# Overflow branches ahead of the expert loop, mask loads tied to expert progress, and unread matmuls at four places

## The diff under test

Mask e from 13 on now waits for `max(e - 17, (e - 13) * 4 // 3)` finished experts, and for the last of the first six gathers instead of the second. The overflow branch of every engine is moved ahead of the expert loop and works with the last mask buffer and row buffer 5, so that the sixth gather comes after it. The end of the loop is now the end of each program. TensorE gets matmuls whose results nothing reads: 48 transposes at the start, 2 before each output projection of the last drain from the third on, 4 and then 3 times 1 before the turns of the last norm, and 14 before the first rows.

```diff
+def mask_due(e, ready):
+    return (e - ready) * 4 // 3
...
+        OV = ROW_BUFS - 1
...
             def load_mask(e):
-                if e >= n_masks:
-                    sp.wait_ge(y_done, e - n_masks + 1)
+                due = max(e - n_masks + 1, mask_due(e, n_masks - len(free[3])))
+                if due > 0:
+                    sp.wait_ge(y_done, due)
                 sp.dma_start(mask[e % n_masks][:, :], masks[e]).then_inc(mask_in[e % n_masks], 16)
...
             sp.wait_ge(late_stored, 32)
-            sp.wait_ge(row_landed[1], 16)
-            load_masks(len(free[3]))
-            load_masks(E - n_masks)
             sp.wait_ge(route, COUNTED)
             with sp.If(sp.value_load(overflow_i[0:1, 0:1], min_val=0, max_val=1) > 0):
...
+            sp.wait_ge(row_landed[ROW_BUFS - 1], 16)
+            load_masks(E - loaded[0])
...
                     elif kind == "out":
+                        if h == HEADS and n > 1:
+                            spin(score_ps[:, 1, 512:1024], 2)
                         project_out(i, h - 1, n)
...
                     elif kind == "r2":
+                        if NT <= n < NT + 4:
+                            spin(ctx_ps[:, 1, :], 4 if n == NT else 1)
                         turn_normed(i, n)
...
             pe.wait_ge(ident_in_place, 16)
+            for _ in range(48):
+                nc.tensor.transpose(score_ps[:, 1, 0:P], ident[:, :], ident[:, :])
             pe.wait_ge(ones_set, 1)
+            def spin(dst, n):
+                for _ in range(n):
+                    mm(dst.rearrange("p (a n) -> p a n", a=4), ones_bf[:, :],
+                       ones_bf[:, :].rearrange("p (a n) -> p a n", a=1).to_broadcast([P, 4, P]), start=True, stop=True)
...
                 if e > 1:
                     pe.wait_ge(rows_copied, e - 1)
-                else:
-                    pe.wait_ge(route, COUNTED)
...
             pe.wait_ge(bank_read, EMPTIED[JOB[(HEADS, "rk", 2)]])
+            spin(work[:, 1, :], 14)
+            pe.wait_ge(route, COUNTED)
+            with pe.If(pe.value_load(overflow_i[0:1, 0:1], min_val=0, max_val=1) > 0):
...
             turn_rows(0)
             for e in range(E):
...
-            for e in range(ROW_BUFS):
+            for e in range(OV):
                 gather(e)
-            for e in range(E):
...
             pool.wait_ge(route, COUNTED)
             with pool.If(pool.value_load(overflow_i[0:1, 0:1], min_val=0, max_val=1) > 0):
...
+            gather(OV)
+            for e in range(E):
+                j = e % Y_BUFS
+                pool.wait_ge(y_added, e + 1)
+                p.indirect_dma_start(out_rows, ...).then_inc(y_out[j], 16)
+                if e + ROW_BUFS < E:
+                    gather(e + ROW_BUFS)
+            for j in range(Y_BUFS):
+                pool.wait_ge(y_out[j], 16 * (E // Y_BUFS))
```

More of the change, by code:

```diff
@@ L458, in _ @@
             sp.wait_ge(late_stored, 32)
-            sp.wait_ge(row_landed[1], 16)
-            load_masks(len(free[3]))
-            load_masks(E - n_masks)
             sp.wait_ge(route, COUNTED)
             with sp.If(sp.value_load(overflow_i[0:1, 0:1], min_val=0, max_val=1) > 0):
-                sp.wait_ge(y_added, E)
                 with sp.Fori(0, TILES) as t:
                     sp.wait_ge(ov_stored, t * E + 1)
-                    sp.dma_start(row_in[0][:, :], rows_d[bass.ds(t * P, P)]).then_inc(ov_rows, 16)
+                    sp.dma_start(row_in[OV][:, :], rows_d[bass.ds(t * P, P)]).then_inc(ov_rows, 16)
                     with sp.Fori(0, E) as e:
                         sp.wait_ge(ov_stored, t * E + e + 1)
-                        sp.dma_start(mask[0][:, :], masks[bass.ds(e, 1)].rearrange("a p n -> (a p) n")
+                        sp.dma_start(mask[-1][:, :], masks[bass.ds(e, 1)].rearrange("a p n -> (a p) n")
                                      ).then_inc(ov_mask, 16)
+                sp.wait_ge(ov_stored, TILES * E + 1)
+            sp.wait_ge(row_landed[ROW_BUFS - 1], 16)
+            load_masks(E - loaded[0])
         @block.tensor
@@ L703, in _ @@
             pe.wait_ge(bank_read, EMPTIED[JOB[(HEADS, "rk", 2)]])
+            spin(work[:, 1, :], 14)
+            pe.wait_ge(route, COUNTED)
+            with pe.If(pe.value_load(overflow_i[0:1, 0:1], min_val=0, max_val=1) > 0):
+                with pe.Fori(0, TILES) as t:
+                    pe.wait_ge(ov_rows, t * 16 + 16)
+                    turn(ctx_ps[:, 0, :], row_in[OV][:, 0:D]).then_inc(ov_turned, 1)
+                    pe.wait_ge(ov_copied, t + 1)
+                    pe.sem_inc(waited_pe, 1)
+                    with pe.Fori(0, E) as e:
+                        pe.wait_ge(ov_weighted, t * E + e + 1)
+                        for c in range(DC):
+                            last = mm(work[:, 0, :], row_t[:, 0, c * P:(c + 1) * P], mask[-1][:, c * D:(c + 1) * D],
+                                      start=c == 0, stop=c == DC - 1)
+                        last.then_inc(ov_y, 1)
+                pe.wait_ge(ov_idx, TILES * E * 3)
             turn_rows(0)
@@ L708, in _ @@
                 multiply(e)
[L710 to L722, removed]
         @block.scalar
@@ L903, in keep_rows @@
                 f(row_t[:, e % 2, :], ctx_ps[:, e % 2, :], ACT.Copy).then_inc(rows_copied, 1)
-            for e in range(E):
-                keep_rows(e)
             act.wait_ge(route, COUNTED)
             with act.If(act.value_load(overflow_i[0:1, 0:1], min_val=0, max_val=1) > 0):
-                act.wait_ge(y_done, E)
                 with act.Fori(0, TILES) as t:
@@ L912, in _ @@
                     f(row_t[:, 0, :], ctx_ps[:, 0, :], ACT.Copy).then_inc(ov_copied, 1)
+            for e in range(E):
+                keep_rows(e)
         @block.vector
@@ L1263, in add_y @@
                                        in1=row_in[i][:, D:ROW], op0=ALU.mult, op1=ALU.add).then_inc(y_added, 1)
[L1265 to L1271, removed]
             with dve.If(dve.value_load(overflow_i[0:1, 0:1], min_val=0, max_val=1) > 0):
-                for j in range(Y_BUFS):
-                    dve.wait_ge(y_out[j], 16 * (E // Y_BUFS))
                 with dve.Fori(0, TILES) as t:
@@ L1280, in _ @@
                         dve.wait_ge(ov_mask, t * (16 * E) + e * 16 + 16)
-                        v.tensor_tensor(mask[0][:, :], mask[0][:, :], weight_ps, ALU.mult).then_inc(ov_weighted, 1)
+                        v.tensor_tensor(mask[-1][:, :], mask[-1][:, :], weight_ps, ALU.mult).then_inc(ov_weighted, 1)
                         v.tensor_scalar(odd[:, :], lowest[:, bass.ds(t, 1)], expert_ids[:, bass.ds(e, 1)],
@@ L1289, in _ @@
                         v.scalar_tensor_tensor(out=y[0][:, :], in0=work[:, 0, :], scalar=gate[:, bass.ds(t, 1)],
-                                               in1=row_in[0][:, D:ROW], op0=ALU.mult, op1=ALU.add).then_inc(ov_idx, 1)
+                                               in1=row_in[OV][:, D:ROW], op0=ALU.mult, op1=ALU.add).then_inc(ov_idx, 1)
+                dve.wait_ge(ov_stored, TILES * E + 1)
+            ahead = 3
+            for e in range(ahead):
+                apply_mask(e)
+            for e in range(E):
+                if e + ahead < E:
+                    apply_mask(e + ahead)
+                add_y(e)
         @block.gpsimd
@@ L1489, in _ @@
                         pool.sem_inc(ov_stored, 1)
+            gather(OV)
+            for e in range(E):
+                j = e % Y_BUFS
+                pool.wait_ge(y_added, e + 1)
+                p.indirect_dma_start(out_rows, bass.IndirectOffsetOnAxis(ap=slot_token[:, e:e + 1], axis=0), y[j][:, :],
+                                     None, bounds_check=B * T - 1, oob_is_err=False).then_inc(y_out[j], 16)
+                if e + ROW_BUFS < E:
+                    gather(e + ROW_BUFS)
+            for j in range(Y_BUFS):
+                pool.wait_ge(y_out[j], 16 * (E // Y_BUFS))
 STEPS_0 = [4 + 4 + 1 + 4, 26]
```

## What the kernel has to compute

```
x = x + attention(layernorm(x))           # 16 heads of 128, 4 key/value groups, rotary, ALiBi, tanh cap, causal
n = layernorm(x)                          # 2048 tokens of 512
p = softmax(n @ router_w.T)               # 32 experts
w_q = clip(round(weight / 0.5), -1, 1) * scale[:, None]
for e in range(32):                       # every token goes to its best expert alone
    y = n @ (w_q * masks[e]).T            # masks[e]: 512 x 512
    out = where(argmax(p) == e, y * max(p), out)
x = x + out
```

## Where the time went without the edit

| what | before |
|---|---|
| time, median of 3 | 1218.87 us (1217.4 to 1220.48) |
| the profiled execution, its time | 1219.42 us |
| the profiled execution, its span | 1217.5 us |
| PE busy | 1124.3 us (92%) |
| DVE busy | 939.2 us (77%) |
| granted TensorE clock, mean | 0.974 |
| granted TensorE clock, 0 to 30 us | 0.94 |
| granted TensorE clock, 1040 to 1050 us | 0.76 |
| PE waits for gathered rows, 1062 to 1207 us | 17.3 us in 10 waits, longest 5.6 |

### Its profile

One profiled execution on the slowest core, in us unless ns is written; L12 is line 12 of the kernel. 1 busy time (PEld: TensorE's weight loads), 2 busy tenths in 40 slices (PEclk: granted clock), 3 DMA queues, 4 the chain that ended last, 5 costly groups with the idle time before them and its releaser, 6 DMA issues. The chain is left out here.

```text
span 1217.5 us, 15824 instructions
## 1 busy us (share of the span) xinstructions
PE 1124.3 (92%) x5551; PEld 895.1 (74%) x5551; DVE 939.2 (77%) x1250; ACT 646.8 (53%) x833; POOL 829.2 (68%) x839
## 2 busy tenths in 40 slices
PE   4979999999999998989999999999999988697996
PEld 3868888888888887788888888888787776343443
DVE  7667888885888996758888888688886688775672
ACT  3366566664665666545666666556666653310110
POOL 3397887785878885587888888677876563143452
PEclk9989999999999998899999999999999999889999
DMA  5020001011011000000210001001001108799851
GB/s 207 19 87 18 27 18 27 18 26 36 10 26 27 18 18 18 18 27 18 94 27 18 27 18 35 21 15 26 27 19 34 53 9 363 284 392 417 314 170 46
DMA packets 31181, 93.53 MB, mean 77 GB/s; under 512 B 4839, under 2 KB 5351, under 8 KB 26864
## 3 DMA queue, kind: packets, MB, share of 16 engines
q1 hardware_dynamic: 22736, 67.28, 15.8%
q0 software_dynamic: 7168, 20.98, 5.0%
q10 hardware_dynamic: 1200, 4.26, 0.9%
HBM read 79.92 MB, written 17.30 MB: 80 GB/s over the span
## 5 line engine op out<-in xcount | busy, mean ns | idle before, releaser
L1350 POOL TENSOR_TENSOR psums<-psums,probs 128x512 f32<-128x512 f32 (+3 forms) x256 | 264.6, 1034 | 76.7 <-ACT probs L754 62.3
L751 ACT ACTIVATE probs<-probs 128x1024 f32<-128x1024 f32 (+1 forms) x160 | 155.9, 974 | 181.0 <-DVE probs L984 180.2
L990 DVE TENSOR_TENSOR p_lo<-probs,p_hi 128x1024 fp32r<-128x1024 f32 (+1 forms) x160 | 192.8, 1205 | 25.0 <-ACT p_hi L764 24.4
L1031 DVE SCALAR_TENSOR_TENSOR acc<-work,rinv,acc 128x512 f32<-128x512 f32 x248 | 179.9, 746 | 33.6 <-PE work L482 33.0
L764 ACT ACTIVATE p_hi<-probs 128x1024 fp32r<-128x1024 f32 (+1 forms) x160 | 155.1, 969 | 73.7 <-POOL probs L1340 52.0
L754 ACT ACTIVATE probs<-probs 128x1024 f32<-128x1024 f32 (+1 forms) x160 | 156.1, 976 | 5.1
L480 PE MATMUL work<-xt_hi,w_hi 128*128 128x512 f32 x320 | 130.9, 409 | 8.7 <-DVE xt_lo L1012 5.8
L480 PE MATMUL ctx_ps<-p_hi,v_hi 128*128 128x512 f32 (+3 forms) x384 | 131.5, 342 | 6.6 <-DVE p_lo L990 6.3
L480 PE MATMUL score_ps<-q_hi,k_hi 128*128 128x512 f32 (+3 forms) x384 | 133.9, 349 | 0.3 <-POOL k_lo L1328 0.3
L481 PE MATMUL score_ps<-q_lo,k_hi 128*128 128x512 f32 (+3 forms) x384 | 133.8, 348 | 0.0
L482 PE MATMUL score_ps<-q_hi,k_lo 128*128 128x512 f32 (+3 forms) x384 | 133.7, 348 | 0.0
(11 more groups left out here) (148 smaller groups left out, 2390.4 us busy)
## 6 DMA issues: line engine op xcount, KB each, us to landing
mask<-masks_dram SPq DMA_DIRECT2D x32, 1024.0 KB, 14.9
w_in<-w_dram SPq DMA_DIRECT2D x45, 256.0 KB, 2.7
wo_in<-wo_dram SPq DMA_DIRECT2D x32, 256.0 KB, 2.6
rows_scratch<-acc SPq DMA_DIRECT2D x2, 2048.0 KB, 7.9
rows_scratch<-late_rows ACTq DMA_DIRECT2D x2, 2048.0 KB, 15.9
acc<-x_dram SPq DMA_DIRECT2D x8, 256.0 KB, 5.2
acc<-x_dram SPq DMA_DIRECT2D x1, 2048.0 KB, 8.6
weight_t<-weight_dram SPq DMA_DIRECT2D x1, 1024.0 KB, 5.0
```

The lines of the kernel that those rows point to most:

```text
L751: f(probs[:, s, 0:w_], probs[:, s, 0:w_], ACT.Tanh, scale=1.0 / (TANH_CAP * DH ** 0.5)).then_inc(tanhed, 1)
L990: v.tensor_tensor(p_lo[:, s, 0:w_], probs[:, c % P_SLOTS, 0:w_], p_hi[:, s, 0:w_].bitcast(F32), ALU.subtract).then_inc(p_split_lo, 1)
L1031: v.scalar_tensor_tensor(out=to, in0=work[:, i % 2, :], scalar=rinv[:, t:t + 1], in1=tile, op0=ALU.mult, op1=ALU.add).then_inc(bank_read, 1)
L1350: p.tensor_tensor(sums, sums, a, ALU.add).then_inc(p_added, 1)
```

## On the chip

Run time went down by 1.2%.

The changed kernel took 1202.84 us (median of 4 runs, 1201.96 to 1207.67) against 1218.13 us (4 runs, 1217.39 to 1220.48) of the kernel before, measured beside it: 15.3 us less, ratio 0.9879 with a 95% interval from 0.9849 to 0.9909. The profiled execution took 1203.06 us with a span of 1201.2 us.

What follows compares the result with a forecast made beforehand. TensorE was taken to bound most of the expert loop, full DMA engines eight stalled experts; 11 + 2 + 1.5 + 1 + 2 - 1 = 16.5 us off 1218.9 gave 1202.4, predicted as 1202.5, range 1197 to 1209 us.

Steps and rivals of the forecast that it cites:

- The loop: Expert loop, 1097.90 to 1141.28 us: three masks in four experts end nearly all of the 12.4 us loss, gaining 11 us.
- The last norm's clock: First logits of the last half: unread matmuls fill waits, 5.70 us goes toward the full clock's 3.61, gaining 2 us.
- The first rows: First expert's turns and product: product at 4.46 us against about 3.44, turns slow too, gaining 1.5 us.
- The opening: Start of the kernel: TensorE's clock there is worth about 1 us of the chain.
- The end: After the last scatter's issue, 8.3 us before the span's end: no branch test behind it, gaining 2 us.
- The branch tests ahead of the loop: Before the expert loop: tests fall mostly into the wait for the first rows, costing 1 us.
- The rival: Expert loop: late masks at 406 of 417 GB/s are waited for, branch tests cost 6 us, 1223 us; slower: chance 0.03.
- the clock's three terms: TensorE's clock at the last half's first logits, the first expert and the opening: gains of 2, 1.5 and 1 us.

## Review

### Why the prediction came out right, and which of its steps missed

The forecast was 1202.4 us, the kernel took 1202.84. The main cause of the gain is the one forecast: the expert loop no longer waits for gathered rows. Other steps missed, and their errors happened to cancel.

**The loop: forecast -11 us, in the trace -12.4.** The step said that eight experts lost 12.4 us waiting for rows behind masks while the DMA engines were full at 417 GB/s, and that three masks in four experts would end this. It held. With nothing but the mask edits in the kernel before, the time fell by 12.0 us and the loop from 132.01 to 120.21 us. With the old mask rule put back into the changed kernel, the loop took 135.87 us and the whole 1220.21 us. With one mask per expert in the changed kernel it took 127.19 us. So of the 16.3 us between the old rule and the new one, both in the changed kernel, 7.6 hang on the rate, and 8.7 on asking for five masks at once and for each later one four experts sooner; both figures rest on one run at one mask per expert.

The demand figures of that step were too high. They counted a scatter as 256 KB; but an expert has 64 tokens on average (2048 over 32), the empty slots lie out of bounds, and the queue of gathers and scatters moved 20.98 MB in all, which is 32 x 524 KB of gathers and 4.2 MB of scatters, 131 KB each. So one mask per expert asks for 1049 + 524 + 131 = 1704 KB in 3.87 us, 440 GB/s and not 474, and three in four for 1442 KB, 373 GB/s and not 406. The trace shows 371. The judgement, over what the engines moved or under it, is the same with both. The Trainium skill, page "DMA: Bandwidth & Descriptors", section "Issuing engines are not separate DMA queues", says that transfers started by any engine interleave on the same 16 DMA engines; the traces agree, since SyncE's masks made GpSimd's gathers up to 21.8 us long, and 10.9 once paced. The same page, section "Where 436 GB/s comes from", puts the ceiling of the fabric at 435.2 GB/s; the stretches of 25 us with a DMA share of 1.02 ran at 413 to 418 here, just below it, which agrees.

**The last norm's clock: forecast -2 us, measured -0.2.** The step said that unread matmuls in the waits would bring the first logits of the last half from 5.70 us to the full clock, and the time would follow. In the changed kernel they took 3.62 us. The step's first half isn't shown and its second failed. Nothing shows that the unread matmuls did it: with the mask edits alone, and with the whole change but the unread matmuls, the logits took 3.62 us as well, and the 5.70 us stand alone among seven profiles. And the time hardly followed. As soon as the logits were short, VectorE's three operations on the weights (1.15, 1.24 and 2.30 us on the chain) ended later than they did, so that the second logits began only 1.0 us earlier. The chain before showed one path and said nothing about how close the next one was. Then TensorE's clock fell a little earlier (granted 0.89 from 1054 to 1056 us and 0.50 from 1056 to 1058), and the last 8 matching matmuls took 1.98 us instead of 1.12; the stretch as a whole gained 0.18 us. From the last split of the attention output to the slot table the three profiles without unread matmuls took 35.48, 35.81 and 36.30 us, and the four with them 34.46 to 35.30; a gain of some tenths of a microsecond may be in that, but no more is shown.

**The first rows: forecast -1.5 us, measured +0.1.** The 14 unread matmuls ran at the low clock from end to end (5.36 us). The clock was up for the first row's turn (0.66 us), and down again after a wait of 1.48 us for the second row; its turn took 1.12 us and the first product 4.61, before 4.46. So the work that was meant to gain met the low clock again. On the chains of seven profiles the first product took 4.46, 4.61 and 5.91 us without unread matmuls, and 4.52, 4.61, 4.61 and 5.09 with them. In the profile with 5.09 us the 14 had taken only 3.18 us and both turns ran at the full clock (0.66 and 0.69 us). That they guard against the worst case of 5.91 us isn't shown: it is one execution.

**The opening: forecast -1 us.** The two traces differ by 2.97 us at the last drain, but the first 460 us hold only 0.4 of it; the rest arose between 464 and 524 us, in code that is not changed, with the clock at 0.66 before and 0.83 after from 500 to 510 us. With the 48 transposes taken out, the ratio to the kernel before was 0.9876 against 0.9879. Nor did they settle the clock from 30 to 36 us: three profiles with them had 1.00, 0.78 and 0.72, four without them 0.72, 0.59, 1.00 and 0.53. An effect of the opening isn't shown; one of a microsecond or so isn't excluded.

**The end: forecast -2 us, measured -0.9.** From the last scaled result to the end of the span it took 10.83 and 10.84 us in two profiles with the branch behind the loop, and 9.95 to 10.01 in five with it ahead. The mechanism was right, the size was guessed at more than double.

**The branch tests ahead of the loop: forecast +1 us, measured 0 on the path.** VectorE stood idle for 1.16 us before its first mask, which then was still long done when the first rows came.

**The rival** said that at 406 of 417 GB/s the late masks would be waited for. That didn't come. Of the four profiles with three masks in four, two had no loop period over 3.9 us, one had a single one of 4.47 and one a single one of 4.21 us, both before the turn of the rows and not before a product with a mask. The DMA engines were busy 92 to 99% of the time from 1075 to 1150 us in them, and the margin is small. Where the longest gather took 10.9 and 10.8 us to land, no period grew; where it took 12.6 and 12.9, one period grew by 0.34 and 0.60 us. So a gather has about 12.3 us before the loop waits for it, an estimate from these rows; the 16.2 us at one mask per expert and the 21.8 of the kernel before lie well above.

Together: the clock's three terms were forecast at 4.5 us and show 0.05 us in the two stretches at the end, and 3.0 us in the attention part, 2.5 of it where the code is unchanged and the granted clock differed; the end gave 0.9 of 2. That the sum agrees to 0.4 us is luck in these terms, and only cutting the two traces into stretches shows it.

### What to carry to other kernels

Where prefetch and latency-bound gathers share the DMA engines, work out the bytes per period and pace the prefetch to stay below what the full stretches moved; an early prefetch isn't free once it makes a short-lead transfer longer than its buffers allow, here about 12.3 us (an estimate). Before counting what a shorter operation on the chain gives, look for the engine that ends next, and count the bytes that a scatter really moves. Matmuls issued to hold the clock should be judged on the row that they are to shorten: here one was 2.1 us shorter, but it was as short in two kernels without such matmuls, and another didn't become shorter at all. So look at a profile without them before crediting them.

### What the runs showed of the hardware that was not expected

- TensorE's clock in an unchanged stretch varies from run to run: from 500 to 510 us it was granted at 0.66, 0.83 or 1.00 in the seven profiles, and the last drain was reached between 1022.5 and 1025.6 us. So a single pair of traces can't show an effect of 3 us on the clock. The Trainium skill, page "TensorE: Matmul & The Clock Gate", section "What's actually happening", says that the gate's own period runs free of the kernel's start, so that the point of change varies. The runs agree in that the point varied; that this is the reason no run here shows.
- The DMA share stood at 0.99 while 371 GB/s were moved, at 1.00 and 1.01 with 390 and 384 in the run with one mask per expert, and at 1.02 with 417. The busy share alone hardly tells a paced stretch from one in which gathers come late; the longest time to landing does, 10.9 us against 16.2 and 21.8.
- A turn of four 128x128 blocks took 1.12 us after only 1.48 us of waiting, and 0.66 us just before it.
